# Rearranging both ends of a mixture-of-experts stage: logits and part of the first shared unit ahead of the stage boundary, four result buffers, spread loads, another order behind the shared expert

**Profile.** How to read it: one execution, slowest core, us unless ns; L and a number is a source line. 1 busy time by engine, 2 the same in 40 slices (tenths; PEclk the granted TensorE clock), 3 DMA queues, 4 the chain that set the end, 5 groups by cost and what they waited for, 6 DMA issues and landing times.

```text
span 432.5 us, 6565 instructions; the slowest of 8 cores (428.4 to 432.5 us)
## 1 busy us (share of the span) xinstructions
PE 377.5 (87%) x2321; PEld 318.7 (74%) x2322; DVE 270.1 (62%) x649; ACT 197.8 (46%) x405; POOL 73.6 (17%) x104
## 2 busy tenths in 40 slices
PE   1999999978999969999998199998997999998664
PEld 1757767776889959999988077687995779997332
DVE  4596876463762331444357965878958968567693
ACT  3590177753422312345467046434446635445372
POOL 4450222110160000000018360200205000000000
PEclk9999999975999979999999589999999999999897
DMA  7992196006323961110324450001007000000001
GB/s 171 279 255 68 48 341 197 1 2 197 108 85 85 309 205 50 49 38 25 123 75 122 133 194 2 0 2 50 2 10 283 0 2 1 2 2 0 0 2 49
DMA packets 15316, 38.51 MB, mean 89 GB/s; under 512 B 3882, under 2 KB 10548, under 8 KB 13108
## 3 DMA queue, kind: packets, MB, share of 16 engines
q1 hardware_dynamic: 14516, 35.99, 27.8%
q0 software_dynamic: 768, 2.10, 1.6%
HBM read 32.58 MB, written 5.51 MB: 88 GB/s over the span
## 4 chain that ended last, share of the span: by engine, by line
PE 46%; DVE 16%; DMA 6%; issue 5%; ACT 3%; POOL 0%; POOLq 0%; DVEq 0%; ACTq 0%; SPq 0%
PE c_p L1388 10%; PE c_yb L1405 6%; DMA moe_outs<-cu_yrow 4%; PE d_pj L114 3%; PE e_sc L2200 3%; PE d_pj L115 2%; PE d_pj L116 2%; PE e_po L2229 2%; PE e_pj L114 2%; DMA fw_w_raw<-in_L_ffn_w_gate 2%; PE e_pj L115 2%; PE e_pj L116 2%; DVE w_attn_lo L1247 1%; DVE f_h L2510 1%; PE d_pkv L1796 1%
## 5 line engine op out<-in xcount | busy, mean ns | idle before, releaser
L1388 PEld LDWEIGHTS c_p<-cu_xg,cr_resident 128*128 128x128 f32 x256 | 30.8, 197 | 0.5
L1222 DVE SCALAR_TENSOR_TENSOR cu_tg<-c_p,ca_b,cu_ts 128x128 f32<-128x128 f32 x32 | 9.0, 344 | 35.3 <-ACT cu_ts L1022 35.3
L1388 PE MATMUL c_p<-cu_xg,cr_resident 128*128 128x128 f32 x256 | 30.8, 280 | 0.0
L991 POOL DMA_INDIRECT cy_yg<-moe_outs,cz_slot_row x8 | 11.6, 1446 | 100.2 <-DMA moe_outs<-cu_yrow 98.1
L1388 PEld LDWEIGHTS c_p<-cu_xg,cw_w 128*128 128x128 f32 x224 | 26.1, 192 | 0.4
L1388 PE MATMUL c_p<-cu_xg,cw_w 128*128 128x128 f32 x224 | 26.1, 275 | 0.0
L582 PEld LDWEIGHTS ab_po<-ab_v,ab_wt 128*128 128x128 f32 x128 | 16.7, 191 | 8.5 <-issue 7.2
L1222 DVE SCALAR_TENSOR_TENSOR cu_tg<-c_p,cz_b_spare,cu_ts 128x128 f32<-128x128 f32 x28 | 7.9, 343 | 23.7 <-ACT cu_ts L1022 23.7
L1022 ACT ACTIVATE cu_ts<-c_p,ca_b 128x128 f32<-128x128 f32 x32 | 9.2, 368 | 26.6 <-PE c_p L1388 26.4
L1405 PE MATMUL c_yb<-cr_resident,cu_tg 128*128 128x256 f32 x64 | 17.0, 414 | 3.5 <-ACT cu_yrow L1039 3.5
L400 ACT ACTIVATE ab_late_pr<-ab_ring,ab_mx 128x128 f32<-128x128 f32 x64 | 18.2, 373 | 2.8 <-DVE ab_mx L480 2.8
(11 more groups left out here) (427 smaller groups left out, 1079.3 us busy)
## 6 DMA issues: line engine op xcount, KB each, us to landing
cr_resident<-in_moe_w SPq DMA_DIRECT2D x8, 1536.0 KB, 12.0
ca_raw<-in_moe_w SPq DMA_DIRECT2D x2, 1536.0 KB, 16.2
cl_next_raw<-in_attn_w SPq DMA_DIRECT2D x2, 1024.0 KB, 18.4
moe_rows<-ca_xn SPq DMA_DIRECT2D x1, 1920.0 KB, 21.1
moe_outs<-cu_yrow SPq DMA_DIRECT2D x15, 128.0 KB, 1.7
cx_xrow<-moe_rows SPq DMA_DIRECT2D x11, 128.0 KB, 2.4
cn_next_raw<-in_attn_w SPq DMA_DIRECT2D x1, 1024.0 KB, 4.8
cm_next_raw<-in_attn_w SPq DMA_DIRECT2D x1, 1024.0 KB, 5.8
```

The costliest lines, as they stand in the source:

```text
L1222: last = dve.scalar_tensor_tensor(tg[t % 2][:, f, :], p2[u % 2][:, f * TILE:(f + 1) * TILE], bias, ts[:, f, :], ALU.add, ALU.mult)
L1388: last = pe.matmul(to[u % 2][:, f * TILE:(f + 1) * TILE], w[:, n, c, f * P:(f + 1) * P], xg[t // GROUP % 2][:, c, r], start=c == 0, stop=c ...
```

**Timings so far.**

| | us |
|---|---|
| median of three runs (lowest, highest) | 435.66 (434.0, 441.02) |
| the profiled execution: its own time / span of its slowest core | 434.35 / 432.5 |
| busy in the span: PE / DVE / ACT / POOL | 377.5 / 270.1 / 197.8 / 73.6 |

**Task.**

```python
x = x + L0_attn(layernorm(x))                       # linear attention, 16 heads
x = x + L0_xattn(layernorm(x), ctx, ctx)            # attention by softmax, 16 heads
# L0_ffn: 8 routed experts, the best 2 of each row, and 2 shared experts
scores = softmax(x @ gate_w + gate_b)               # x: normalised residual, 512 rows a core
weights, indices = top_k(scores, 2)
expert(x) = (silu(x @ w1 + b1) * (x @ w2 + b2)) @ w3 + b3      # 256 -> 512 -> 256
x = x + mean(shared experts) + sum(weights * routed experts)
x = x + L1_attn(layernorm(x))                       # linear attention, 16 heads of 64
x = x + L1_xattn(...); x = x + L1_ffn(...)
```

**Change tried.** The rows' transposes are moved into the loop of the attention block as far as they are ready, in other banks; the logits and half of the columns (256 of 512) of the first unit of shared expert 0 are computed in the attention block's stage, into banks that the next stage goes on with. Four row buffers for results stand in place of two (the two new ones lie in tiles free after the scatter), and the loads of expert 7 and of the next layer's first two weights are issued between the first stores. Behind the shared expert, gathered rows are added before the shared sum, two by two, and the last splits of the next layer's weights go into the next layer.

```diff
@@ -209,6 +209,8 @@
     ROWS_WEIGHTS, ROWS_STATS = (4, 5, 8), (HEADS_2 + 3, HEADS_2 + NG + 2)
+    ROWS_TURN = (ROWS_STATS[0] + 2, ROWS_STATS[1] + 2)
+    ROWS_HIGH = (ROWS_TURN[0] + 1, ROWS_TURN[1] + 1)
     turns = sorted([(O_TURN + NG * b, "o", b) for b in range(NB)] + [(X_TURN + NG * b, "x", b) for b in range(NB)])
@@ -258,12 +260,13 @@
     m = [ps(f"m{i}", [P, CT]) for i in range(2)]
+    ahead.gate_bank, ahead.up_bank, ahead.logit_bank = ring[0], ring[1], po[0]
     units = [r[:].rearrange("p (h t) -> p h t", h=4) for r in ring]
     po_heads = [p[:].rearrange("p (h c) -> p h c", h=H0) for p in po]
     pairs = [t[:].rearrange("p (c t) -> p c t", c=KD) for t in m]
     turned = m[0][:, 0:D].rearrange("p (c t) -> p c t", c=KD)
     value_bank = [t[:, 0:D] for t in po + m]
-    rows_bank = [t[:, 0:D].rearrange("p (c t) -> p c t", c=KD) for t in (m[1], ring[0], ring[1], m[0])]
+    rows_bank = [t[:, 0:D].rearrange("p (c t) -> p c t", c=KD) for t in (m[1], m[1], m[0], m[1])]
 
@@ -405,10 +408,13 @@
                 act.activation(qt[:, b, :, :], turned, ACT.Copy, scale=float(H0E) ** -0.5).then_inc(turned_done, 1)
-        for b in range(NB):
-            ahead.rows_high(act, b, rows_bank[b])
-            if b < NB - 1:
-                ahead.token_high(act, b)
+            if i in ROWS_HIGH:
+                ahead.rows_high(act, ROWS_HIGH.index(i), rows_bank[ROWS_HIGH.index(i)])
+        for b in range(2):
+            ahead.token_high(act, b)
+        ahead.rows_high(act, 2, rows_bank[2])
+        ahead.token_high(act, 2)
+        ahead.rows_high(act, 3, rows_bank[3])
 
@@ -529,6 +535,7 @@
                     ahead.norm(dve, b)
+                    ahead.rows_low(dve, 1, rows_bank[1])
             if i in ROWS_WEIGHTS:
@@ -536,10 +543,11 @@
                     ahead.norm(dve, b)
-        for b in range(NB):
-            if b == NB - 1:
-                ahead.norm(dve, b)
-            ahead.rows_low(dve, b, rows_bank[b])
+                    if b == 1:
+                        ahead.rows_low(dve, 0, rows_bank[0])
+        ahead.rows_low(dve, 2, rows_bank[2])
+        ahead.norm(dve, 3)
+        ahead.rows_low(dve, 3, rows_bank[3])
 
@@ -652,12 +660,18 @@
                 turn("x", b, xn, xn2_done)
-
-        pe.wait_ge(y_done, NB)
+            if i in ROWS_TURN:
+                pe.wait_ge(y_done, NB)
+                ahead.turn(pe, ROWS_TURN.index(i), rows_bank[ROWS_TURN.index(i)])
+
+        pe.wait_ge(turned_done, len(turns))
+        ahead.turn(pe, 2, rows_bank[2])
         pe.wait_ge(exp_done, NU)
-        pe.wait_ge(turned_done, len(turns))
+        ahead.first_products(pe, ring[0], ring[1])
+        ahead.turn(pe, 3, rows_bank[3])
+        pe.wait_ge(o2_done, NB - 1)
         for b in range(NB):
-            ahead.turn(pe, b, rows_bank[b])
+            ahead.logits(pe, b, po[0])
 
...
@@ -783,6 +797,8 @@
         pe.wait_ge(self.xn_done, b + 1)
+        if b % 2:
+            pe.wait_ge(self.xlo_done, b // 2 + 1)
         for c in range(KD):
@@ -805,7 +821,24 @@
         dve.wait_ge(self.xhi_done, b + 1)
-        dve.tensor_tensor(self.x_lo[:, :, s], bank, self.x_hi[:, :, s].bitcast(F32), ALU.subtract)
+        dve.tensor_tensor(self.x_lo[:, :, s], bank, self.x_hi[:, :, s].bitcast(F32), ALU.subtract).then_inc(self.xlo_done, 1)
+
+    def first_products(self, pe, gate, up):
+        pe.wait_ge(self.lo_done, 3)
+        pe.wait_ge(self.xlo_done, 2)
+        for n, to in enumerate((gate, up)):
+            hi, lo = (w[:, n * KD * FH:(n + 1) * KD * FH].rearrange("p (c f) -> p c f", c=KD) for w in (self.hi0, self.lo[0]))
+            for c in range(KD):
+                three_pass(pe, to[:, 0:2 * P], hi[:, c, 0:P], lo[:, c, 0:P], self.x_hi[:, c, 0:2 * P], self.x_lo[:, c, 0:2 * P],
+                           c == 0, c == KD - 1)
+
+    def logits(self, pe, b, bank):
+        pe.wait_ge(self.xlo_done, b + 1)
+        s = slice(b * P, (b + 1) * P)
+        for c in range(KD):
+            for part in (self.x_hi, self.x_lo):
+                pe.matmul(bank[:, 2 * b * NE:2 * (b + 1) * NE], part[:, c, s], self.gw_parts[:, c, :],
+                          start=c == 0 and part is self.x_hi, stop=c == KD - 1 and part is self.x_lo)
 
...
@@ -857,7 +891,7 @@
     row_at = k.end["cu_"]
-    yrow = [top(f"yrow{i}", [P, D]) for i in range(2)]
+    yrow = [top(f"yrow{i}", [P, D]) for i in range(2)] + [ahead.xn[:, b, :] for b in range(YROWS - 2)]
     wt = k.space(row_at, "ct_")("wt", [P, CT])[0:EC, :]
@@ -889,9 +923,9 @@
     ps = k.banks("c_")
-    p1 = [ps(f"p1{i}", [P, CT]) for i in range(2)]
-    p2 = [ps(f"p2{i}", [P, CT]) for i in range(2)]
+    p1, p2 = zip(*((ps(f"p1{i}", [P, CT]), ps(f"p2{i}", [P, CT])) for i in range(2)))
     mixed, yb = ps("mixed", [P, CT]), ps("yb", [P, CT])
+    p1, p2, mixed = (ahead.gate_bank, p1[1]), (ahead.up_bank, p2[1]), ahead.logit_bank
     po = [ps(f"po{i}", [P, CT]) for i in range(2)]
...
@@ -962,11 +996,12 @@
         load_expert(6)
-        load_expert(7)
-        load_next(0)
-        load_next(1)
         for t in range(NTILES):
             store_rows(t)
+            if t == 0:
+                load_expert(7)
+            elif t in (2, 4):
+                load_next(t // 2 - 1)
             if t > 0 and t + FORMED + XROWS - 1 < NTILES:
...
@@ -1034,9 +1069,11 @@
             act.wait_ge(tile_down, t + 1)
-            if t >= 2:
-                act.wait_ge(y_stored[t % 2], 16 * (t // 2))
-            act.activation(yrow[t % 2][:], y_bank, ACT.Copy).then_inc(yrow_done, 1)
+            if t == 2:
+                act.wait_ge(scattered, 16 * 2 * NB)
+            if t >= YROWS:
+                act.wait_ge(y_stored[t % YROWS], 16 * (t // YROWS))
+            act.activation(yrow[t % YROWS][:], y_bank, ACT.Copy).then_inc(yrow_done, 1)
 
...
@@ -1087,22 +1124,23 @@
                 copy_down(t + 1 - NE)
-        next_high(0, 0)
+            if t >= NTILES - 2:
+                next_high(0, t - (NTILES - 2))
         gate_shared(1, 0)
         results(NTILES - 1)
-        next_high(0, 1)
+        next_high(1, 0)
         hidden_hi(1, 0)
         gate_shared(1, 1)
-        next_high(1, 0)
+        next_high(1, 1)
         hidden_hi(1, 1)
         gate_shared(1, 2)
-        next_high(1, 1)
+        next_high(2, 0)
         hidden_hi(1, 2)
         gate_shared(1, 3)
         hidden_hi(1, 3)
-        for i in (2, 3):
-            for j in range(2):
-                next_high(i, j)
+        next_high(2, 1)
+        for j in range(2):
+            next_high(3, j)
 
...
@@ -1280,50 +1317,40 @@
                 low1(t - 2)
-        next_low(0, 0)
-        product_shared(1, 0)
-        hidden_lo(1, 0)
-        next_low(0, 1)
-        product_shared(1, 1)
-        hidden_lo(1, 1)
-        next_low(1, 0)
-        product_shared(1, 2)
-        hidden_lo(1, 2)
-        next_low(1, 1)
-        product_shared(1, 3)
-        hidden_lo(1, 3)
-        for i in (2, 3):
-            for j in range(2):
+            if t >= NTILES - 2:
+                next_low(0, t - (NTILES - 2))
+        for h, (i, j) in enumerate(((1, 0), (1, 1), (2, 0), (2, 1))):
+            product_shared(1, h)
+            hidden_lo(1, h)
+            if h < KF - 1:
                 next_low(i, j)
-        dve.wait_ge(shared_down, NSH)
-        for b in range(NB):
-            dve.tensor_tensor(res_tile(k, b), sums[b], res_tile(k, b), ALU.add).then_inc(shared_added, 1)
-
         def accumulate(b):
             r = res_tile(k, b)
-            dve.wait_ge(shared_added, b + 1)
             dve.wait_ge(gathered[b], 32)
             dve.scalar_tensor_tensor(r, yg[:, b, :], col[:, 2, b:b + 1], r, ALU.mult, ALU.add).then_inc(sum_step, 1)
-            dve.wait_ge(sum_step, b + 1)
-            dve.scalar_tensor_tensor(r, yg[:, NB + b, :], col[:, 4, b:b + 1], r, ALU.mult, ALU.add).then_inc(k.res_done["c"], 1)
-
+            dve.wait_ge(sum_step, 2 * b + 1)
+            dve.scalar_tensor_tensor(r, yg[:, NB + b, :], col[:, 4, b:b + 1], r, ALU.mult, ALU.add).then_inc(sum_step, 1)
+
+        def add_shared(b):
+            r = res_tile(k, b)
+            dve.wait_ge(shared_down, NSH)
+            dve.wait_ge(sum_step, 2 * b + 2)
+            dve.tensor_tensor(r, sums[b], r, ALU.add).then_inc(k.res_done["c"], 1)
+
+        k.split_rest = next_low
         accumulate(0)
+        next_low(2, 1)
         accumulate(1)
+        add_shared(0)
+        add_shared(1)
         following.vector(dve, 0)
         accumulate(2)
         following.vector(dve, 1)
         accumulate(3)
+        add_shared(2)
+        add_shared(3)
 
     def tensor(pe):
-        def logits():
-            for b in range(NB):
-                s = slice(b * P, (b + 1) * P)
-                for c in range(KD):
-                    for part in (x_hi, x_lo):
-                        last = pe.matmul(mixed[:, 2 * b * NE:2 * (b + 1) * NE], part[:, c, s], ahead.gw_parts[:, c, :],
-                                         start=c == 0 and part is x_hi, stop=c == KD - 1 and part is x_lo)
```

(34 more changed lines are left out.)

**Forecast.** TensorE was taken to set the pace wherever the change acts, except in three gaps; savings of 3.5 (perhaps one more), 6.5 and 5.5 us, together 15.5 to 16.5, gave 419.5 us, range 415 to 426.

**After the run.**

| | before | after |
|---|---|---|
| median of the timed runs, us | 438.34 (4 runs, lowest 434.0) | 426.2 (4 runs, lowest 420.89) |
| profiled execution, its own time, us | 434.35 | 430.7 |
| span by core, median of the eight, us | 429.5 | 416.6 |

What follows compares the result with a forecast made beforehand.

Steps and rivals of the forecast that it cites:

- The start: Start of the stage: most logit products and half a shared unit move into TensorE's idle time, saving 3.5 us.
- The optional microsecond: Start of the stage: one more microsecond if the denser work keeps the clock up.
- The routed tiles: Routed tiles: four buffers and the store ahead of load 7 remove TensorE's idle time and slow products, 6.5 us.
- Behind the shared expert: Behind shared expert 1: VectorE's statistics 4 us earlier, normalisation ahead of the memset 1 us, clock half: 5.5 us.
- The last half microsecond: Behind shared expert 1: TensorE's shorter idle time gives back perhaps half a microsecond of clock.
- That what follows simply moves forward: Behind the three gaps: a chain of dependent stages that should simply move forward.
- The rival: Loads sharing the store queue arrive late, shifted work meets other waits; only the start's 3.5 us stay: 432 us.

Runs made afterwards that it cites:

- the start alone: Kernel before with only rows transposed in the attention block's loop, logits and half the first shared unit ahead of the barrier: ratio 0.9971.
- the tail alone: Kernel before with only the new VectorE order behind shared expert 1, ScalarE's splits ordered alike, and two splits moved into the next layer: ratio 0.9956.

**Why the prediction was right in its sum, and where it missed.**

The main cause of the 13 us is that three idle gaps of TensorE were filled or shortened: 4.5 us at the stage's start (32.7 to 28.2), 4.3 us among the routed tiles (93.2 to 88.9) and 5.9 us behind the shared expert (12.9 to 7.0), 14.7 us together, of which 2.1 us were given back later. Each gap was closed by its own part of the change: put alone on the kernel before, the parts shortened their own stretch by 3.6, 4.3 and 5.9 us, and no other. What closed them was, in this order: logits and half of the first shared expert's first products computed ahead of the stage boundary; a result buffer that is free in time; and another order of VectorE's work, with GpSimd's memset held back. The forecast was 419.5 us, 16 us less; the measured ratio of 0.9696 makes it 422 from 435.

**The start, forecast at 3.5 us and perhaps one more for the clock: right, 4.5.** It was put down as 1 us from the logits and 2.6 from half of a unit of shared products. With the logits alone moved, the stretch took 31.8 us, so they bring 0.9, and the half unit 3.6: an estimated 2.6 for the products (12 of them, 0.21 us apart at half clock) and 1.0 for the clock. The optional microsecond came in this execution, but it does not come on every core: with the same start put alone on the kernel before, the logits of four cores stayed at half clock, and the stretch shortened by 3.6 us only.

**The routed tiles, forecast at 6.5 us: the mechanism was right, the size was not, 4.3.** A first store behind four large loads left the third result without a buffer. The 6.5 us were read from the slowest core, which before the change paid both the idle time and, behind it, a down product and a tile at half clock. Four cores had a half-clock stretch there and took 94.1 to 95.4 us for the tiles, the other four 91.6 to 92.3; after the change all took 88.9. So the term is 2.7 to 6.5 us by core, and since the time is that of the slowest core, its worth depends on which core is slowest for other reasons. Of the two measures named, four buffers and a store ahead of load 7, each alone makes 88.9 us: the pair was taken for one remedy, and one half is spare. That a queue begins what it is given in order is what the Trainium skill states for each DMA engine's ring (page "DMA: Bandwidth & Descriptors", section "Queues, rings and completion order"); the store's 17.39 us behind the loads agree with it.

**Behind the shared expert, forecast at 5.5 us: 5.9 in the stretch itself, but half a microsecond of the 5.5 had the wrong sign.** Four microseconds were to come from the order of VectorE's work and one from taking the memset out from beside the normalisation. With the memset put back the stretch took 8.4 us, 1.45 more, and VectorE's two applications of the normalisation lasted 2.2 us and not 0.7; that leaves 4.4 to the order. The last half microsecond was to be clock, given back by TensorE's shorter idle time. The projections right behind took 17.7 us and not 17.1, so the clock cost 0.6 there; the larger gain inside the stretch hides it in the sum.

**That what follows simply moves forward: wrong, by 2.1 us.** This is the step that failed. The stretch behind was 182.9 us before, in the median core, and 185.0 after. Of it 0.7 us are the two weight splits that the tail moved into the next layer, which the forecast had taken off one side and not put on the other; they are there (42.1 against 41.4 us) in every kernel that has the move. The rest is the clock. Before, three cores of eight spent over 184.8 us from the first projection to the end and had a half-clock stretch at 328 to 332; the others had none there and spent 182.5 to 182.9. With only the four buffers put in, code behind the tiles unchanged, seven of eight cores spent over 184.4 us. The chain of waits of core 4 before, and of core 2 of the kernel with four buffers, at the same projection:

```profile
333.34 0.50 PE e_pj L114
333.84 0.23 PE e_pj L115
334.07 0.23 PE e_pj L116
```

```profile
325.94 0.71 PE e_pj L114
326.65 0.43 PE e_pj L115
327.08 0.43 PE e_pj L116
```

The same products take 0.23 us in one and 0.43 in the other. The layer's own first projections show the same: a half-clock stretch begins in the gap behind the shared expert, and after the change it still ran for 5.6 us of the projections on core 3, against 3.1 to 3.6 us in the five cores before that took 17.1 us for them; with the memset put back it was 4.2 us, they took 17.1 us, and all from the first projection to the end 183.6. Why the clock falls at the later place, 328 to 332, in most cores of one kernel and few of another is not settled: TensorE waits there in both, and no run here varied that wait alone. The Trainium skill, page "TensorE: Matmul & The Clock Gate", Part 1, says that one kernel can show different numbers of slow matmuls from run to run; here the eight cores of one execution differ in the same way, three with the half-clock stretch and five without.

**The rival**, that loads and shifted work would meet other waits and only 3.5 us stay, did not come. With the loads spread, the latest store landed after 8.8 us with two buffers and after 6.7 in the whole change, and all eight cores took the same 88.9 us for the tiles.

**What to carry to other kernels.**

Size an idle gap of TensorE on every core, not on the slowest alone: the same wait cost 2.7 us in one and 6.5 us in another, by whether the clock fell behind it. Where a result waits for a store that waits behind loads, a longer ring of buffers or an earlier store is enough; try one before building both. Count work that is moved out of one stretch in the stretch that it is moved to, and expect to keep only a part of a few microseconds saved ahead of a TensorE stretch that starts at half clock. Where the time is that of the slowest core, look at that core too: alone, parts that shortened the median core by 3.4 and 4.7 us shortened the slowest by about one.

**What the runs showed that was not expected.**

- Filling an idle time of TensorE was worth more than the work put into it: 12 half-wide products (2.6 us at 1.2 GHz) were worth 3.6 us, since on most cores the logits behind them then ran at full clock, 0.11 us apart on core 3 and not 0.21 as on core 4 of the kernel without them.
- A saving may be real and worth little: holding back one memset shortened the tail by 1.45 us, and the median span by 0.4 us, by one execution of each kernel.
- Each part alone shortened the median span less than its own stretch, 2.1, 2.7 and 3.4 us for 3.6, 4.3 and 5.9, as each met the longer stretch behind (184.2 to 184.9 us against 182.9). The whole change met it once.
- The slowest core moved even less. Over the nine executions that each ratio counts, the median core's span fell by 3.4 us with the start alone and by 4.7 with the tail alone, the slowest core's by 0.9 and 1.1. In the profiled execution before, the four cores that lost time to the clock among the tiles (94.1 us and more) are not the three that lost it behind (over 184.8). With the tail alone five cores had both (93.9 to 95.4 and 184.8 to 185.2 us), and such a core sets the time. Four buffers or spread loads take the first loss away in every core.
- After the change the gathered rows begin to matter: on core 5 the chain behind the shared expert runs through GpSimd's gathers, and the first projection came 0.6 us later behind the shared expert's last product than on core 3 (7.6 and 6.9 us).

```profile
225.75 5.74 DMA cy_yg<-moe_outs,cz_slot_row
231.51 0.49 DVE res L1330
```
